# Attention prologue: where the constant value columns are written, which engine normalises k, and how the stacks are stored

### Which function is being tuned?

```python
x = x + _L0_attn_a_ref(_layernorm(x, axis=-1), W_qkv, q_scale, k_scale, W_out)

def _L0_attn_a_ref(x, W_qkv, q_scale, k_scale, W_out):
    qkv = jnp.einsum('bsd,de->bse', x, W_qkv)
    q, k, v = jnp.split(qkv, 3, axis=-1)
    q = _layernorm(q, q_scale)          # (t - mu) * rsqrt(var + 1e-6) * scale
    k = _layernorm(k, k_scale)
    ...
    scores = jnp.einsum('bshd,bthd->bhst', q / jnp.sqrt(Hd), k)   # causal mask, softmax
    ctx = jnp.einsum('bhst,bthd->bshd', attn, v)
    return jnp.einsum('bsd,de->bse', ctx.reshape(B, S, D), W_out)
```

### What does the change do?

The stacks in DRAM get a row order in which both halves of the partitions lie together, so that a store is one transfer from 128 partitions where it was two from 64: six transfers a chunk, where it was twelve. The loads read the same bytes into the same places through a different source pattern. For chunks 1 to 3, k is normalised by ScalarE (scale and bias, the bias a new small product on GpSimd) and q by VectorE as before. GpSimd writes the constant columns and clears `mwide` at the start and between the powers of x. The turned q and k of the last chunk go to PSUM banks 0 and 1, not 6 and 7. On ScalarE, `take_x(3)` goes ahead of `take_qkv(2)`.

```diff
--- before.py
+++ after.py
@@ -109,7 +109,7 @@
         left, right, table = cstb[:, 0:P], cstb[:, P:2 * P], cstb[:, 2 * P:320]
 
 
-        stacks = [nc.dram_tensor(name, [NC, 2, MROW, PAIRS * CH], BF16, kind="Internal").ap() for name in ("q_stack", "k_stack")]
+        stacks = [nc.dram_tensor(name, [NC, MROW // HD, 2, HD, PAIRS * CH], BF16, kind="Internal").ap() for name in ("q_stack", "k_stack")]
 
 
 
@@ -360,7 +360,9 @@
                 v_out = sem("a_v_out")
                 qk_var = sem("a_qk_var")
                 qk_rstd = sem("a_qk_rstd")
-                qk_normed = sem("a_qk_normed")
+                k_bias = sem("a_k_bias")
+                q_normed = sem("a_q_normed")
+                k_normed = sem("a_k_normed")
                 qk_turned = sem("a_qk_turned")
                 high = sem("a_high")
                 rest_ready = sem("a_rest_ready")
@@ -375,22 +377,23 @@
                     for s in (0, 1):
                         r = 0
                         for n in (3, 2, 1):
-                            for side in (0, 1):
-                                half = slice(side * P // 2, (side + 1) * P // 2)
-                                if s == 0:
-                                    src = parts[c][half, s, 0:n, :]
-                                else:
-                                    src = parts[c][half, s, 3 - n:4 - n, :].to_broadcast([P // 2, n, CH])
-                                sp.dma_start(bass.AP(tensor=stacks[s].tensor, offset=((c * 2 + side) * MROW + r * HD) * row,
-                                                     ap=[[CH, P // 2], [HD * row, n], [1, CH]]), src).then_inc(stored[c], 16)
+                            if s == 0:
+                                src = parts[c][:, s, 0:n, :]
+                            else:
+                                src = parts[c][:, s, 3 - n:4 - n, :].to_broadcast([P, n, CH])
+                            sp.dma_start(bass.AP(tensor=stacks[s].tensor, offset=(c * MROW + r * HD) * 2 * row,
+                                                 ap=[[CH, P], [HD * 2 * row, n], [1, CH]]), src).then_inc(stored[c], 16)
                             r += n
 
                 def stack(sp, c):
-                    sp.wait_ge(stored[c], 16 * 12)
+                    sp.wait_ge(stored[c], 16 * 6)
                     for side in (0, 1):
                         for dst, src in ((Qs, stacks[0]), (Ks, stacks[1])):
                             sp.dma_start(dst[64 * side:64 * side + MROW, :, c * CH:(c + 1) * CH],
-                                         src[c, side].rearrange("r (n t) -> r n t", n=PAIRS)).then_inc(stacked[c], 16)
+                                         bass.AP(tensor=src.tensor, offset=(c * 2 * MROW + side * HD) * PAIRS * CH,
+                                                 ap=[[2 * HD * PAIRS * CH, MROW // HD], [PAIRS * CH, HD], [CH, PAIRS], [1, CH]])).then_inc(stacked[c], 16)
+
+                QKB = (6, 6, 6, 0)
 
                 def small_x(i, c):
                     return small[:, i, c * TPC:(c + 1) * TPC]
@@ -439,15 +442,24 @@
                                 o = slice(s * TPC, (s + 1) * TPC)
                                 nc.gpsimd.tensor_tensor(qsmall[:, 5, c, o], qsmall[:, 4, c, o], neghalf[:, 0:TPC],
                                                         ALU.pow).then_inc(qk_rstd, 1)
-
-                        for c in range(NC):
-                            x_power(c)
+                            if c >= 1:
+                                pool.wait_ge(qk_rstd, 2 * c + 2)
+                                nc.gpsimd.tensor_tensor(qsmall[:, 6, c, o], qsmall[:, 0, c, o], qsmall[:, 5, c, o],
+                                                        ALU.mult).then_inc(k_bias, 1)
+
+                        def constant_columns(half):
+                            nc.gpsimd.memset(half[:, :, :, HD:HD + 1], 1.0)
+                            nc.gpsimd.memset(half[:, :, :, HD + 1:P // GH], 0.0)
+
+                        nc.gpsimd.memset(mwide[:], 0.0)
+                        constant_columns(vg[0])
+                        x_power(0)
+                        x_power(1)
+                        constant_columns(vg[1])
+                        x_power(2)
+                        x_power(3)
                         for c in range(NC):
                             qk_power(c)
-                        nc.gpsimd.memset(mwide[:], 0.0)
-                        for half in vg:
-                            nc.gpsimd.memset(half[:, :, :, HD:HD + 1], 1.0)
-                            nc.gpsimd.memset(half[:, :, :, HD + 1:P // GH], 0.0)
 
                     @block.vector
                     def _(dve):
@@ -479,21 +491,20 @@
                                 for s in (0, 1):
                                     ins = nc.vector.bn_stats(stats[:, c * 2 * TPC + s * TPC + t, :], qk[:, c, s, t, :])
                             link(ins)
-                            variance(stats[:, c * 2 * TPC:(c + 1) * 2 * TPC, :], lambda i: qsmall[:, i, c, :], 1e-6, 0.5, qk_var)
-
-                        def qk_normalise(c):
-                            for s in (0, 1):
-                                dve.wait_ge(qk_rstd, 2 * c + s + 1)
-                                for t in range(TPC):
-                                    i = s * TPC + t
-                                    ins = nc.vector.tensor_scalar(qk[:, c, s, t, :], qk[:, c, s, t, :], qsmall[:, 0, c, i:i + 1],
-                                                                  qsmall[:, 5, c, i:i + 1], ALU.subtract, ALU.mult)
-                                ins.then_inc(qk_normed, 1)
+                            variance(stats[:, c * 2 * TPC:(c + 1) * 2 * TPC, :], lambda i: qsmall[:, i, c, :], 1e-6, -0.5, qk_var)
+
+                        def qk_normalise(c, s):
+                            dve.wait_ge(qk_rstd, 2 * c + s + 1)
+                            for t in range(TPC):
+                                i = s * TPC + t
+                                ins = nc.vector.tensor_scalar(qk[:, c, s, t, :], qk[:, c, s, t, :], qsmall[:, 0, c, i:i + 1],
+                                                              qsmall[:, 5, c, i:i + 1], ALU.add, ALU.mult)
+                            ins.then_inc((q_normed, k_normed)[s], 1)
 
                         def take_rest(c):
                             for s in (0, 1):
                                 dve.wait_ge(high, 2 * c + s + 1)
-                                nc.vector.scalar_tensor_tensor(out=rest[:, c % 2, s, :], in0=ps[:, 6 + s, :], scalar=scale[:, s:s + 1],
+                                nc.vector.scalar_tensor_tensor(out=rest[:, c % 2, s, :], in0=ps[:, QKB[c] + s, :], scalar=scale[:, s:s + 1],
                                                                in1=parts[c][:, s, 0, :], op0=ALU.mult,
                                                                op1=ALU.subtract).then_inc(rest_ready, 1)
 
@@ -514,18 +525,19 @@
                         x_variance(2)
                         x_variance(3)
                         qk_variance(0)
-                        qk_normalise(0)
+                        qk_normalise(0, 0)
+                        qk_normalise(0, 1)
                         qk_variance(1)
                         dve.wait_ge(scales_loaded, 32)
                         take_rest(0)
                         take_low(0)
-                        qk_normalise(1)
+                        qk_normalise(1, 0)
                         qk_variance(2)
                         qk_variance(3)
                         take_rest(1)
+                        qk_normalise(2, 0)
                         take_low(1)
-                        qk_normalise(2)
-                        qk_normalise(3)
+                        qk_normalise(3, 0)
                         take_rest(2)
                         take_low(2)
                         take_rest(3)
@@ -554,11 +566,11 @@
 
                         def turn_qk(c):
                             for s in (0, 1):
-                                pe.wait_ge(qk_normed, 2 * c + s + 1)
-                                if c >= 1:
+                                pe.wait_ge((q_normed, k_normed)[s], c + 1)
+                                if c in (1, 2):
                                     pe.wait_ge(rest_ready, 2 * (c - 1) + s + 1)
                                 for t in range(TPC):
-                                    ins = nc.tensor.transpose(ps[:, 6 + s, t * P:(t + 1) * P], qk[:, c, s, t, :], ident)
+                                    ins = nc.tensor.transpose(ps[:, QKB[c] + s, t * P:(t + 1) * P], qk[:, c, s, t, :], ident)
                                 ins.then_inc(qk_turned, 1)
 
                         pe.wait_ge(tables_loaded, 16)
@@ -605,12 +617,20 @@
                                 act.wait_ge(scales_loaded, 32)
                             for s in (0, 1):
                                 act.wait_ge(qk_turned, 2 * c + s + 1)
```

(15 more changed lines are left out.)

### What does the profiler show before the change?

One profiled execution on the slowest core, in us unless ns is written; L12 is line 12 of the kernel. 1 busy time (PEld: TensorE's weight loads), 2 busy tenths in 40 slices (PEclk: granted clock), 3 DMA queues, 4 the chain that ended last, 5 costly groups with the idle time before them and its releaser, 6 DMA issues. The chain is left out here.

```text
span 1177.9 us, 18330 instructions
## 1 busy us (share of the span) xinstructions
PE 1009.3 (86%) x6327; PEld 523.2 (44%) x6327; DVE 808.1 (69%) x1504; ACT 510.3 (43%) x1048; POOL 432.2 (37%) x506
## 2 busy tenths in 40 slices
PE   5587899999999999879868976899994996799993
PEld 3232322322222332456645424566662664566662
DVE  6886989999889780288987976533337786733335
ACT  5344577588777677532113102133334431133333
POOL 3320110011011111137862871266652785156661
PEclk9598999999999899979979997999996997899997
DMA  6753500000000000242100201011112210111114
GB/s 127 173 97 55 108 2 2 1 2 2 1 1 2 2 2 2 95 125 70 52 1 10 80 18 36 14 43 42 44 36 81 63 36 1 36 39 41 43 41 122
DMA packets 50207, 51.50 MB, mean 44 GB/s; under 512 B 7668, under 2 KB 39804, under 8 KB 50108
## 3 DMA queue, kind: packets, MB, share of 16 engines
q1 hardware_dynamic: 45128, 40.11, 13.7%
q0 software_dynamic: 4992, 10.23, 3.2%
HBM read 33.22 MB, written 16.91 MB: 43 GB/s over the span
## 5 line engine op out<-in xcount | busy, mean ns | idle before, releaser
L731 DVE TENSOR_REDUCE mpart<-ps 128x2 f32<-128x1024 f32 (+3 forms) x320 | 324.7, 1061 | 48.0 <-PE ps L782 30.6
L859 ACT ACTIVATE arena<-ps 128x512 f32<-128x512 f32 (+3 forms) x640 | 291.7, 542 | 133.1 <-PE ps L799 132.6
L799 PE MATMUL ps<-arena 51*128 51x512 bf16 (+3 forms) x640 | 175.6, 357 | 13.2 <-DMA arena<-mrow 5.8
L813 PE MATMUL ps<-arena,w 128*32 128x512 f32 (+3 forms) x1280 | 154.2, 554 | 2.7 <-ACT arena L859 2.2
L782 PE MATMUL ps<-arena 51*128 51x512 bf16 (+3 forms) x640 | 141.7, 361 | 13.2 <-DVE mpart L731 5.8
L701 POOL TENSOR_SCALAR_AFFINE_SELECT arena<-arena 128x512 f32<-128x512 f32 x64 | 40.8, 637 | 300.1 <-ACT arena L859 230.1
L1697 ACT ACTIVATE arena<-ps 128x512 f32<-128x512 f32 x78 | 46.6, 598 | 214.7 <-PE ps L1763 200.2
L1104 POOL TENSOR_TENSOR arena<-arena 128x512 f32<-128x512 f32 x96 | 121.1, 1274 | 42.4 <-DVE arena L1156 42.1
L799 PEld LDWEIGHTS ps<-arena 51*128 51x128 bf16 x640 | 49.3, 94 | 167.5 <-ACT arena L859 131.1
L1156 DVE TENSOR_TENSOR_SCAN arena<-ps,arena 128x512 f32<-128x512 f32 x96 | 118.3, 1253 | 0.4 <-POOL arena L1109 0.4
L1607 DVE COPY arena<-ps 128x128 f32<-128x128 f32 x78 | 22.8, 292 | 135.8 <-PE ps L1753 96.9
(11 more groups left out here) (267 smaller groups left out, 1479.4 us busy)
## 6 DMA issues: line engine op xcount, KB each, us to landing
w<-in_w SPq DMA_DIRECT2D x2, 2048.0 KB, 10.9
arena<-results SPq DMA_DIRECT2D x16, 256.0 KB, 5.0
arena<-q_stack SPq DMA_DIRECT2D x8, 384.0 KB
arena<-k_stack SPq DMA_DIRECT2D x8, 384.0 KB
arena<-g_v SPq DMA_DIRECT2D x9, 256.0 KB, 3.9
arena<-r_v SPq DMA_DIRECT2D x9, 256.0 KB, 3.6
arena<-l_v SPq DMA_DIRECT2D x9, 256.0 KB, 3.6
tokens<-arena SPq DMA_DIRECT2D x8, 256.0 KB, 2.4
```

The source lines that it names most:

```text
L731: nc.vector.tensor_reduce(out=mpart[:, 2 * pl:2 * pl + 2, t, kc], in_=ps[:, bank:bank + 2, 0:width], axis=AX.X, op=ALU.max).then_inc(ring_ ...
L799: nc.tensor.matmul(ps[:, n % ST, off:CH], rows(Ks, j % 2, 2 * g + j // 2, kt * P, (kt + 1) * P), rows(Qs, j % 2, 2 * g + j // 2, c * CH + ...
L813: ins = nc.tensor.matmul(ps[32 * j:32 * j + 32, O, off:CH], vg[kt // (NT // 2)][:, kt % (NT // 2), g * GH + j, :], probs[:, u % 2, j, off: ...
L859: nc.scalar.activation(probs[:, n % 2, j[0], off:CH], ps[:, (GH * n + j[0]) % ST, off:CH], ACT.Exp, scale=float(HD) ** -0.5).then_inc(exp_ ...
```

### How fast was the old version?

| what | value |
|---|---|
| time, median of 3 runs | 1174.83 us (1173.61 to 1175.95) |
| span of the profiled execution | 1177.9 us |
| VectorE busy in 30 to 50 us of the span | 18.7 of 20 us |
| TensorE busy in 30 to 50 us | 7.9 of 20 us |
| DMA share and rate, 44 to 50 us (loads of chunk 0) | 1.12, 153 to 167 GB/s |
| DMA share and rate, 52 to 54 us (stores of chunk 1) | 1.09, 379 GB/s |
| TensorE busy, 96 to 100 us | 0 of 4 us |
| granted TensorE clock, 90 to 96 us and 98 to 108 us | 1.00 and 0.50 of full speed |

### Faster or slower?

Run time went up by 0.77%.

The changed kernel takes 1183.19 us (median of 4 runs, 1181.18 to 1186.04) where the kernel before takes 1174.39 us beside it (4 runs): a ratio of 1.0077, 95% interval 1.0060 to 1.0095. It is slower by about 9 us.

The account below looks back on a forecast made before the run. The prediction took two chains ending together in the prologue as the bound, VectorE's work and the store-load transfers. Savings of 4 + 4 + 3 = 11 us gave 1164 us, range 1157 to 1170.

Parts of the forecast that it names:

- that the loads would merely start earlier: Chunk 1's loads: they move by the 4 us saved in issuing stores; chunk 2's loads gain another 4 us.
- strongest way to the other side: Transfers: new load pattern or 128-partition stores run slower by the 4 us saved, half-clock stretches grow; about 1178 us, slower 0.04.
- The way from a chunk's first store to its first load: SyncE's issuing: six fewer stores at 0.66 us each take 4 us from the 9.4 us before the first load.
- its slow stretch: VectorE in the prologue: its last 16 normalisations took 8.75 us beside GpSimd's memsets; moving those gives it 4.5 us.
- the first block end some 6 us sooner: Prologue: moved memsets give VectorE 4.5 us, k on ScalarE another 2 to 3 us.
- VectorE's time is not a gain by itself: Prologue: VectorE's earlier end alone is not the gain, since chunk 1's maxima wait for transfers.
- The sum of 11 us: Whole kernel: 4 us at chunk 1, 4 us at chunk 2, 3 us from the half-clock stretch partly going.
- 4, 8 and 11: Running total: 4 us from chunk 1's loads, another 4 from chunk 2's, 3 from half-clock time; nothing from chunk 3.
- The rival: In the follow-up experiments: work moved between engines, or the clock behind longer pauses, costs the time; no chance given.

### Why was the prediction wrong?

The forecast was 1164 us, 11 us faster than before; measured were 1183.19 us against 1174.39, a ratio of 1.0077 (1.0060 to 1.0095).

**The main cause.** The change stores q and k to DRAM in an order in which the rows of one side lie in six blocks of eight, and loads them back with a pattern whose outermost count is six. In those loads the share of busy DMA engines is 0.41, and it was 1.12 with 48 rows in one piece. That is the share of about six engines of 16, and the loads moved 111 to 122 GB/s where it was 147 to 171. The attention waits for these loads. With the loads alone changed to 48 even rows (the stores and all other parts of the change kept, the columns of q and k reordered on the host) the kernel took 1164.23 us, a ratio to before of 0.9917 (0.9892 to 0.9942); with 12 blocks of four rows the share was 0.81 and the time 1167.92 us. The shares 0.41, 0.81 and 1.11 go as 6, 12 and 16. The Trainium skill says this outright: DMA: Bandwidth & Descriptors, section "Why a DMA increments its semaphore by 16 and not by 1", has a transfer take the largest number of engines up to 16 that divides the size of the slowest dimension of both patterns. The three shares agree with it.

**The step that failed: that the loads would merely start earlier.** The prediction took 4 us from the stores of each chunk and moved the loads by that, with their length as before. Their length was the term that changed. The loads of chunk 1, from first issue to the product that waits for them, took 17.1 us instead of 12.6. They also began only 0.6 us sooner (55.16 instead of 55.80 us), because the stores of chunk 1 stand behind the slower loads of chunk 0 in the same queue: SyncE had issued the last of these stores at 49.65 us, and with the same stores and the loads of 48 even rows at 44.61 us, where chunk 1's loads then began at 52.53 us. So chunk 1 came 3.9 us later (72.25 instead of 68.36 us) and not 4 us sooner. For chunk 2 the way from the first load to the scores took 18.6 us instead of 12.3; its stores gave 3.5 us back (6.6 us instead of 10.1 from first store to first load), and the scores began 7.3 us later (108.39 instead of 101.11 us). The prediction named this as its strongest way to the other side, slow loads from the new pattern at 1178 us, but it sized them by the 4 us saved in issuing and gave all of slower a chance of 0.04; the loads of chunk 1 became 4.5 us longer and the way from chunk 2's first load to its scores 6.3 us longer, against the 3.5 us that the stores of a chunk gave back.

**What the diff could have told.** The new source pattern begins with a count of six, and the loads of before kept all 16 engines busy. A look at the outermost count beside that share would have put this first among the outcomes.

**The steps that held.** The way from a chunk's first store to its first load, with half as many stores, took 3.5 us less for chunks 0 and 2 (forecast 4). VectorE lost its slow stretch: 0.28 us a normalisation instead of 0.55, and its last work of the block ended at 47.12 us instead of 52.07, 5 us sooner. The forecast had the first block end some 6 us sooner; the attention's first product came only 1.2 us sooner, since it waits for the loads of chunk 0. As forecast, VectorE's time is not a gain by itself: with the old transfers and all of the moved work the kernel took 1176.7 us, a ratio of 1.0015 (1.0002 to 1.0028), for the transfer chain still ended last.

The sum of 11 us fits where the loads keep 16 engines busy. With 48 even rows the kernel was 10.1 us faster than before. In its trace chunk 1 came 4.3 us sooner (64.05 instead of 68.36 us), the scores of chunk 2 began 9.0 us sooner without a wait (92.16 instead of 101.11), and the row maxima next after chunk 3's loads were set 10.9 us sooner (135.12 instead of 146.03); the forecast added up 4, 8 and 11. Its stretch of 84 to 110 us ran at a granted clock of 1.00 (the 2.4 GHz level); before, 98 to 108 us ran at 0.50 (1.2 GHz), where the clock fell within a wait of TensorE of 5.5 us. Part of this is luck: chunk 1's loads were issued 3.3 us sooner, not 4, and became 1.1 us shorter (11.5 instead of 12.6 us), which the forecast had left as they were. And it is another kernel than the one forecast.

**The rival.** The moved work of the engines and the clock are not the cause: the kernel before with only the new transfers took 1181.78 us, a ratio of 1.0061 (1.0042 to 1.0081), nearly all of the loss. What the moved work adds to the gain with 48 even rows was not tried by itself. Nor is it settled why, with the old transfers and the moved work, the loads of chunk 1 were issued 1.3 us later than before in the profiled execution.

### What carries over to other kernels?

When a layout in DRAM is changed for the sake of one side's transfers, read the pattern of the other side too: its outermost count first, and the DMA share of its stretch in the trace before and after. An order of rows that suits both sides (here 48 even rows for the loads, with the same stores) costs the kernel nothing where the columns of a weight can be permuted ahead of time. Work taken off a busy engine gains nothing while another chain, here store, load and wait, ends last.

### What did the runs show beyond that?

Sixteen engines did not load faster than twelve: 12 blocks moved 157 GB/s at a share of 0.81, and 48 rows 151 GB/s at 1.11 (both 60 to 62 us), while six engines still moved 111 to 122 GB/s. So something other than the number of engines bounds these loads, each into 48 partitions, from somewhere between six and twelve on. What it is was not tried. The stores are not bound in this way: those of chunk 0 in the changed kernel, from 128 partitions, reached 376 GB/s at a share of 1.08 (32 to 34 us), and those of chunk 1 in the kernel before, from 64 partitions, 379 GB/s at 1.09 (52 to 54 us).

Slow loads also hold up the issuing engine. With 48 even rows SyncE issued the last load of chunk 0 in 0.47 us; with six blocks the same issue took 3.36 us, and the three q stores behind it took 5.43 us where the first three had taken 1.46. With 48 even rows the issuing was held up too, but later and for less time: the q stores took 1.80 us and the k stores 4.74, and all was issued 8.5 us after the first load of chunk 0 (36.09 to 44.61 us) instead of 14.0 (35.67 to 49.65).
